# Attention over normalised channels: maxima from 128-row products, and small turns moved from VectorE to TensorE

## What was changed

The maxima products take all 128 rows of q and k where they took 64; the second 64 rows hold the low part of k and a copy of the high part of q. Only the first unit of every other group keeps 64 rows. The maxima and the column sums are turned by a product with an identity matrix on TensorE (`eye`, loaded at the start), and VectorE reads the result from PSUM; the eight transposes and the sum over the four quarters on VectorE go. The joining of the maxima, the reciprocals and the early output products move to other places in the order. In the first and the last weighing of a group the products go head by head, and ScalarE takes the first head's half as soon as that head is complete. The diff is cut to its core: the renamed semaphores are left out.

```diff
@@ -73,7 +73,7 @@
     UNITS = 2 * QT
     UNITS_BEFORE = 3
     JOIN_AT = MT - UNITS_BEFORE
-    WHOLE_AT, SUM_AT, QUADS_AT, RECIP_AT, SCALE_AT = 2, 0, 1, 2, 6
+    WHOLE_AT, SUM_AT, QUADS_AT, RECIP_AT, SCALE_AT = 2, 0, 1, 1, 6
     LO_AFTER = 3
     ALTERNATE = PROJ_STEPS + LO_AFTER + 1
@@ -99,7 +99,7 @@
     OUT_BANKS = (4, 5, 2, 3, 0, 1)
     EARLY_OUTS = 2
-    EARLY_AT = {STEPS - EARLY_OUTS * (KT - 1) + m: (m % EARLY_OUTS, m // EARLY_OUTS) for m in range(EARLY_OUTS * (KT - 1))}
+    EARLY_AT = {86: ((1, 0),), 87: ((1, 1),), 88: ((1, 2),), 90: ((1, 3),), 91: ((0, 0),), 92: ((0, 1),), 93: ((1, 4),), 94: ((0, 2),), 95: ((0, 3), (0, 4))}
     Q_SLOTS = 3
     SETS = (6, 10)
     SET_AT = (1, 4)
@@ -131,11 +131,10 @@
         stats = sb("stats", [P, A, KA * HALVES, 6])
         scalars = sb("scalars", [P, A, 11])
         half_max = sb("half_max", [P, 2, QT, 2])
-        neg_max = sb("neg_max", [P, SQUARE])
-        flipped = sb("flipped", [SQUARE, P])
+        neg_max = sb("neg_max", [P, 2 * QT])
+        eye = sb("eye", [P, P + SQUARE])
         turned = [sb(f"turned{s}", [2 * QT, P], F32R) for s in range(2)]
         part = sb("part", [P, SQUARE])
-        quads = sb("quads", [SQUARE, TURNS, SQUARE])
         compact = sb("compact", [SQUARE, SQUARE])
@@ -349,6 +348,7 @@
             load_x(0)
             sp.dma_start(avg[:], avg_in).then_inc(avg_here, 16)
+            sp.dma_start(eye[:], eye_in).then_inc(eye_here, 16)
             load_piece(0)
             load_piece(1)
             load_x(1)
@@ -366,8 +366,8 @@
                 g, t = s // MT, s % MT
                 if s + LOAD_BEFORE in PIECE_AT:
                     load_piece(PIECE_AT[s + LOAD_BEFORE])
-                if completed(s - 2) is not None:
-                    copy_hi(completed(s - 2))
+                if completed(s - 1) is not None:
+                    copy_hi(completed(s - 1))
                 if g > 0 and t == RECIP_AT:
                     store_recip(g - 1)
                 if g + 1 < G and t == JOIN_AT:
@@ -428,17 +428,40 @@
                 p, t, h = g // 2, u // 2, u % 2
                 wait(pe, max_done, g * UNITS + u)
+                high_only = u == 0 and g % 2 == 0
                 if u == 0:
                     pe.wait_ge(qk_hi_done, 2 * (4 * p + 3 + g % 2))
+                if u == (0 if g % 2 else 1):
+                    pe.wait_ge(qk_lo_done, 2 * (4 * p + 2))
+                    pe.wait_ge(copies_in[p % 2 * 4 + 2 + g % 2], 32 * (p // 2 + 1))
+                if u == 0 and g > 1:
+                    pe.wait_ge(neg_done, g)
+                if u == 1 + UNITS_BEFORE and g > 1:
+
+                    pe.wait_ge(recip_done, g - 1)
                 for i in range(2):
-                    mm = pe.matmul(banks[:, i, :], q[g % Q_SLOTS][OWN[i], i, 0, t * P:(t + 1) * P],
-                                   k[p % 2][OWN[i], i, 0, h * BANK:(h + 1) * BANK], start=True, stop=True)
+                    rows_of = OWN[i] if high_only else slice(0, P)
+                    mm = pe.matmul(banks[:, i, :], q[g % Q_SLOTS][rows_of, i, 0, t * P:(t + 1) * P],
+                                   k[p % 2][rows_of, i, 0, h * BANK:(h + 1) * BANK], start=True, stop=True)
                 mm.then_inc(rows_ready, 1)
+
+            def turn_maxima(g, bank):
+
+                pe.wait_ge(joined, g + 1)
+                pe.matmul(psum[0:2 * QT, bank, 0:P], neg_max[:], eye[:, 0:P], start=True, stop=True).then_inc(rows_turned, 1)
+
+            def add_quads(g, bank):
+
+                pe.wait_ge(part_done, g + 1)
+                pe.matmul(psum[0:SQUARE, bank, 0:SQUARE], part[:], eye[:, P:P + SQUARE], start=True, stop=True).then_inc(total_ready, 1)
             def scores(s):
                 g, t = s // MT, s % MT
                 p, half = g // 2, g % 2
                 keys = slice(t * P, (t + 1) * P)
+                if s == 0:
+
+                    pe.wait_ge(neg_done, 1)
                 if t == 0:
                     pe.wait_ge(qk_lo_done, 2 * (4 * p + 3 + half))
                     for m in (0, 1) if half == 0 else ():
@@ -465,17 +488,19 @@
                 g, t = s // MT, s % MT
                 if t == 0:
                     pe.wait_ge(v_lo_done, g // 2 + 1)
-                for c, probs in enumerate((p_hi, p_lo)):
-                    if c == 0:
-                        pe.wait_ge(p_hi_done, 2 * (s + 1))
-                    else:
+                pe.wait_ge(p_hi_done, 2 * (s + 1))
+
+                order = [(i, c) for i in range(2) for c in range(2)] if t in (0, MT - 1) else [(i, c) for c in range(2) for i in range(2)]
+                for i, c in order:
+                    if c == 1:
                         pe.wait_ge(p_lo_done, s + 1)
-                    for i in range(2):
-                        if t == 0 and c == 0:
-
-                            wait(pe, whole_done, 2 * g - 1 + i if g else 0)
-                        mm = pe.matmul(psum[:, VALUES + i, :], v_parts[g // 2 % 2][:, t, 2 * i:2 * i + 2, :].rearrange("p f d -> p (f d)"),
-                                       probs[:, s % SPLITS, i * BANK:(i + 1) * BANK], start=(t == 0 and c == 0), stop=(t == MT - 1 and c == 1))
+                    if t == 0 and c == 0:
+
+                        wait(pe, whole_done, 2 * g - 1 + i if g else 0)
+                    mm = pe.matmul(psum[:, VALUES + i, :], v_parts[g // 2 % 2][:, t, 2 * i:2 * i + 2, :].rearrange("p f d -> p (f d)"),
+                                   (p_hi, p_lo)[c][:, s % SPLITS, i * BANK:(i + 1) * BANK], start=(t == 0 and c == 0), stop=(t == MT - 1 and c == 1))
+                    if t == MT - 1 and (i, c) == (0, 1):
+                        mm.then_inc(first_head, 1)
                 mm.then_inc(pv_done, 1)
             def out_products(n, kt):
@@ -523,6 +548,9 @@
                     pe.wait_ge(qk_lo_done, 4)
                 if u < UNITS:
                     maximum_unit(0, u, rows_first)
+                if u == UNITS + 1:
+                    pe.wait_ge(eye_here, 16)
+                    turn_maxima(0, SCORES)
             for s in range(16 - CHUNKS_BEFORE, 0):
                 project_chunk(s + CHUNKS_BEFORE)
                 if s == 1 - 2 * UNITS_BEFORE:
@@ -537,6 +565,12 @@
                 chunk_first = s // MT > 0 and s % MT == WHOLE_AT
                 if not chunk_first:
                     scores(s)
+                if s % MT == JOIN_AT and s // MT + 1 < G:
+                    turn_maxima(s // MT + 1, ROWS)
+                if s % MT == QUADS_AT and s > MT:
+
+                    pe.wait_ge(max_done, min(s + UNITS_BEFORE + UNITS, G * UNITS))
+                    add_quads(s // MT - 1, ROWS)
                 if s < PROJ_STEPS:
                     project_chunk(s + CHUNKS_BEFORE)
                 if chunk_first:
@@ -546,8 +580,10 @@
                 if s == min(EARLY_AT):
                     pe.wait_ge(max_done, G * UNITS)
-                if s in EARLY_AT:
-                    out_products(*EARLY_AT[s])
+                for n, kt in EARLY_AT.get(s, ()):
+                    if (n, kt) == (0, 0):
+                        pe.wait_ge(recip_done, G - 1)
+                    out_products(n, kt)
                 if s >= LAG:
                     weigh(s - LAG)
             for s in range(STEPS - LAG, STEPS):
@@ -555,11 +591,14 @@
             pe.wait_ge(p_hi_done, 2 * STEPS)
+            add_quads(G - 1, SCORES + 1)
             for kt in range(KT - 1):
                 out_products(EARLY_OUTS, kt)
             for n in range(len(OUTS)):
                 wait(pe, y_done, n - len(OUT_BANKS) + 1)
+                if OUT_BANKS[n % len(OUT_BANKS)] == SCORES + 1 and n < len(OUT_BANKS):
+                    pe.wait_ge(recip_done, G)
                 for kt in range(KT - 1 if n <= EARLY_OUTS else 0, KT):
                     out_products(n, kt)
@@ -629,9 +668,12 @@
             def take_low(g):
-                act.wait_ge(pv_done, MT * (g + 1))
                 wait(act, whole_done, 2 * g)
                 for i in range(2):
+                    if i == 0:
+                        act.wait_ge(first_head, g + 1)
+                    else:
+                        act.wait_ge(pv_done, MT * (g + 1))
                     act.copy(low_half[OWN[i], :], psum[OTHER[i], VALUES + i, :]).then_inc(low_taken, 1)
             def split_hi(g):
@@ -781,22 +823,15 @@
             def join_halves(g):
                 dve.wait_ge(max_done, (g + 1) * UNITS)
-                wait(dve, flips, TURNS * g)
-                dve.tensor_reduce(neg_max[:, 0:2 * QT].rearrange("p (i t) -> p i t", i=2), half_max[:], AX.X, ALU.min).then_inc(joined, 1)
-
-            def turn_maxima(g):
-                dve.wait_ge(joined, g + 1)
-                wait(dve, neg_done, g)
-                for b in range(TURNS):
-                    rows_of = slice(b * SQUARE, (b + 1) * SQUARE)
-                    dve.transpose(flipped[:, rows_of], neg_max[rows_of, :]).then_inc(flips, 1)
-
-            def maxima_rows(g):
-
-                dve.wait_ge(flips, TURNS * (g + 1))
```

(64 more changed lines are left out.)

## What the kernel has to compute

```python
# x: (8, 768, 32, 32) float32; 12 heads of 64 channels; N = 1024 tokens
def layer(x, Wq, Wk, Wv, Wp):
    xn = group_norm(x, groups=32, eps=1e-5)           # per image
    q, k, v = (einsum('oc,bchw->bohw', W, xn).reshape(B, 12, 64, 1024) for W in (Wq, Wk, Wv))
    scores = einsum('bhdn,bhdm->bhnm', q, k) / sqrt(64)
    attn = softmax(scores, axis=-1)
    out = einsum('bhnm,bhdm->bhdn', attn, v).reshape(B, 768, 32, 32)
    return x + einsum('oc,bchw->bohw', Wp, out)
```

## The kernel as it stood

| | before |
|---|---|
| median of the runs | 497.02 us |
| the profiled execution, its time / its span on the slowest core | 496.49 / 494.9 us |
| TensorE matmul busy | 452.6 us (91%) |
| TensorE weight load busy | 334.9 us (68%) |
| VectorE busy | 365.6 us (74%) |
| GpSimd busy | 316.4 us (64%) |
| ScalarE busy | 286.8 us (58%) |
| TensorE in the chain that ended last | 75% of the span |
| VectorE busy, 210 to 250 us | 34.9 of 40 us |
| GpSimd busy, 210 to 250 us | 32.0 of 40 us |
| TensorE granted clock, 50 to 370 us | 1.00 |
| TensorE granted clock, 370 to 400 / 400 to 430 / 430 to 460 us | 0.89 / 0.94 / 0.94 |

### Profiler output for the unedited kernel

The page is one execution under the profiler, slowest core; times in us unless marked ns, Lnnn a source line. Parts: engine busy times, 40 slices in busy tenths (PEclk is TensorE's granted clock), DMA queues, the critical chain, the costliest instruction groups (busy, mean ns, idle before and its releaser), DMA issues.

```text
span 494.9 us, 7451 instructions; the slowest of 8 cores (492.3 to 494.9 us)
## 1 busy us (share of the span) xinstructions
PE 452.6 (91%) x1918; PEld 334.9 (68%) x1918; DVE 365.6 (74%) x499; ACT 286.8 (58%) x524; POOL 316.4 (64%) x149
## 2 busy tenths in 40 slices
PE   0689999999999999999999999999997978788997
PEld 0569988966766676666767667676664556577885
DVE  3776433069998988989998898998888999983111
ACT  0556311257767677776776767767775779873000
POOL 0539200037968679796897869887796979991600
PEclk9999999999999999999999999999997989998999
DMA  7463000011121111211111120013021111104444
GB/s 222 134 192 96 23 0 1 0 36 40 24 41 52 28 55 44 53 24 33 44 42 55 43 55 22 23 54 76 22 61 38 33 33 54 41 15 128 128 131 146
DMA packets 14488, 28.96 MB, mean 59 GB/s; under 512 B 2704, under 2 KB 2928, under 8 KB 14448
## 3 DMA queue, kind: packets, MB, share of 16 engines
q1 hardware_dynamic: 14448, 28.48, 20.8%
HBM read 18.94 MB, written 3.19 MB: 45 GB/s over the span
## 4 chain that ended last, share of the span: by engine, by line
PE 75%; issue 8%; DVE 6%; POOL 5%; ACT 4%; DMA 2%; DVEq 0%; SPq 0%; ACTq 0%; POOLq 0%
PE psum L477 18%; PE psum L405 17%; PE psum L460 14%; PE psum L422 10%; PE psum L487 9%; PE psum L434 7%; POOL p_lo L684 4%; DVE v L821 2%; DMA v<-in_x 2%; ACT p L626 1%; ACT low_half L635 1%; POOL v L694 1%; ACT p_hi L628 1%; DVE parts L807 1%; DVE scalars L759 1%
## 5 line engine op out<-in xcount | busy, mean ns | idle before, releaser
L684 POOL TENSOR_TENSOR p_lo<-p,p_hi 128x1024 fp32r<-128x1024 f32 x96 | 231.4, 2418 | 67.8 <-ACT p_hi L628 65.1
L626 ACT ACTIVATE p<-psum 128x512 f32<-128x512 f32 x192 | 116.1, 605 | 80.6 <-PE psum L460 80.2
L779 DVE TENSOR_REDUCE half_max<-psum 128x2 f32<-128x1024 f32 x96 | 117.0, 1219 | 61.0 <-PE psum L434 58.0
L807 DVE TRANSPOSE_TENSOR_REDUCE parts<-p 128x32 f32<-128x1024 f32 x96 | 118.7, 1237 | 3.9 <-ACT p L626 1.7
L628 ACT ACTIVATE p_hi<-psum 128x512 fp32r<-128x512 f32 x192 | 116.8, 608 | 0.0
L405 PE MATMUL psum<-xn,w_parts 128*128 128x512 f32 x432 | 111.8, 391 | 3.8 <-ACT xn L591 2.8
L460 PE MATMUL psum<-q,k 128*128 128x512 f32 x384 | 105.9, 398 | 0.6 <-DMA q<-turned 0.4
L405 PEld LDWEIGHTS psum<-xn,w_parts 128*128 128x128 f32 x432 | 80.6, 188 | 21.9 <-issue 5.1
L460 PEld LDWEIGHTS psum<-q,k 128*128 128x128 f32 x384 | 72.8, 191 | 18.8 <-issue 2.8
L477 PE MATMUL psum<-p_hi,v_parts 128*128 128x512 f32 x192 | 72.7, 451 | 12.8 <-DVE v L821 12.8
L477 PE MATMUL psum<-p_lo,v_parts 128*128 128x512 f32 x192 | 61.9, 404 | 5.2 <-POOL p_lo L684 5.2
(11 more groups left out here) (79 smaller groups left out, 435.0 us busy)
## 6 DMA issues: line engine op xcount, KB each, us to landing
raw_weights<-in_wqk SPq DMA_DIRECT2D x10, 384.0 KB, 4.1
v<-in_x SPq DMA_DIRECT2D x6, 512.0 KB, 9.1
k<-k SPq DMA_DIRECT2D x24, 128.0 KB, 2.3
q<-q SPq DMA_DIRECT2D x24, 128.0 KB, 2.3
recip_all<-recip_rows SPq DMA_DIRECT2D x24, 128.0 KB, 3.1
p<-in_x SPq DMA_DIRECT2D x12, 256.0 KB, 3.3
out<-p SPq DMA_DIRECT2D x12, 256.0 KB, 3.3
v<-in_wv SPq DMA_DIRECT2D x6, 384.0 KB, 3.6
```

The costliest lines, as they stand in the source:

```text
L626: act.activation(p32[:, s % P_SLOTS, place], psum[:, bank + i, :], ACT.Exp, scale=SCALE).then_inc(exp_done, 1)
L684: pool.tensor_tensor(p_lo[:, s % SPLITS, :], p32[:, s % P_SLOTS, :], f32(p_hi[:, s % SPLITS, :]), ALU.subtract).then_inc(p_lo_done, 1)
L779: dve.tensor_reduce(half_max[:, :, u // 2, u % 2], banks, AX.X, ALU.max, negate=True).then_inc(max_done, 1)
L807: dve.tensor_reduce(parts[:, t, :], p32[:, s % P_SLOTS, :].rearrange("p (c j) -> p c j", j=SQUARE), AX.X, ALU.add, apply_transpose=True).t ...
```

## Measured

New time over old: 1.0063, so slower.

| | before | after |
|---|---|---|
| median of 20 runs each | 497.08 us | 500.75 us |
| ratio, 95% interval | | 1.0063 (1.0043 to 1.0084) |
| the profiled execution, its time / its span | 496.49 / 494.9 us | 500.53 / 499.0 us |

The account below looks back on a forecast made before the run. TensorE was taken to set the pace from 90 to 370 us. Gains of 15.6 (bubbles), 7.5 (bank waits) and 1.5 us (last groups), less 5.5 for round trips, gave 19 us: 478 us, range 470 to 487.

Parts of the forecast that it names:

- the round trips: TensorE waiting for VectorE's joined maxima and sums, and before the rows bank is rewritten: 0.6 us a group, 5.5 us lost.
- The bubble around the 64-row products: Weighing products behind the maxima fall from 1.12 to 0.91 us: 0.2 us a unit, about 78 units, 15.6 us gained.
- The wait for the two banks at a group's start: 12.8 us over 11 groups; earlier copy out and less VectorE work return 0.85 us a group, 7.5 us over nine.
- The last three groups: Where GpSimd's low parts set much of the pace: only some 1.5 us gained, the output products after them nothing.
- The other side: Bubble comes from switching products and stays, round trips stall TensorE 1.5 us a group: about 503 us; slower by over 1%: 0.02.

## Looking back

### Why the prediction was wrong

The prediction was 478 us from a sum of 19 us gained; the kernel took 500.75 us, 0.6% more than before. Two steps failed. The gains were put at 24.6 us, and with both turns left on VectorE the change brings 9.2 (487.87 us). The cost of the round trips was put at 5.5 us, and the two turns on TensorE cost 12.9 together. The second is what makes the kernel slower than before; the first is the larger part of the 23 us between forecast and measurement.

**The main cause: turning the maxima on TensorE costs 13.6 us.** The changed kernel with the maxima turned back on VectorE, and joined there in their place of before, took 487.11 us for 500.75 (ratios to the kernel before 0.9807 and 1.0063); with the sums on VectorE in both, the maxima's turn costs 14.0 us (487.87 and 501.86 us). A group of eight steps takes 28.3 us with the maxima turned on VectorE and 29.5 with them turned on TensorE. The trace splits it, for the group at 212 us: 0.7 us in which TensorE waits for VectorE to reduce and join the last unit, 0.3 us from the product to the next one, and 0.1 us in the products behind it, 1.1 in all; every other group has 1.4. Before, TensorE went on to the next group's units while VectorE joined and turned out of SBUF, and from 130 to 430 us it waited once, for 0.4 us, for the turned maxima to arrive. Now TensorE is a link of that chain, with the bank that the next unit needs. With the product put 1 us later in the step the kernel still took 500.01 us, because the wait came back at the next unit. The four VectorE transposes of 0.2 us each that the product replaces had cost TensorE nothing there.

The term that failed here is that of 0.6 us a group for the new round trips, 5.5 us in all. It was an allowance without a row behind it, and it took the maxima and the sums together. The maxima's turn alone cost 1.2 us a group in the middle of the kernel, and 13.6 us over all 12 groups.

**The bubble around the 64-row products** (a lost product slot of 0.2 us a unit, 15.6 us). The lost slot was real and came back to the hundredth: 0.45 + 0.91 us for 0.43 + 1.12. The Trainium skill, "TensorEngine Tiling (Array Packing)", section "Key Properties", has it that switching between tiling modes drains TensorE; the trace agrees in so far as the slot is lost beside the 64-row products and gone without them, though no run here separates a drain from another cause. The conversion into time failed: 128 rows, with the copies they need one step earlier, brought 3.0 us (494.35 for 497.34). A group should have got 1.6 us shorter and got 0.7. At its start, where the additions of VectorE free the two banks, TensorE waited longer than before: the unit and the first weighing took 3.47 us instead of 2.78. And in two groups of eight a granted clock of 0.76 and 0.81 followed on that wait, and the group took 30.1 us. The prediction called VectorE over 90% busy at the shorter step and then charged nothing to the bubbles for it: that is the step that failed here.

**The wait for the two banks at a group's start** (0.85 us a group, 7.5 us). The products in order by head, with the moved output products, brought 6 us on top of the 128 rows (487.87 us, ratio 0.9819, against 0.9940), but not by the way that was forecast. The first head's earlier copy out brought nothing: TensorE waited 1.35 us for the first bank where it had waited 1.37, since VectorE was the one that came late. The order in which the two banks are wanted brought 0.2 us a group. The rest of the gain in the middle, 3.4 us in the slowest core, is that no group was slow any more, none of 64 on the eight cores where 14 of 64 had taken 30.1 us. The order by head is the only difference there; why the clock then held, with a first wait as long, is not shown. That the sum came near 7.5 is luck.

**The sums' turn** was counted with the costs. It was neutral: 487.87 us with both turns on VectorE, 487.11 with only the sums on TensorE. It costs TensorE about 1.5 us a group and saves it as much at the additions in the next step, where the wait of 1.4 us a group is gone.

**The last three groups** (1.5 us). From the ninth group's additions to the end it was 119.8 us before and 119.9 after. With the maxima on VectorE it was 117.0, so the other edits gained 2.8 us there, and the maxima's turn took them back.

**The other side.** The prediction's way to a slower kernel was that the bubble stays while the round trips cost 1.5 us a group, 503 us. Its time was near, half of its mechanism was not: the bubble went. What it had about right is the size of the round trips, 13.5 us for the 12.9 measured.

In numbers, from the medians: 128 rows with the earlier copies -3.0 us, order by head and output products -6, sums on TensorE -0.8 (no more than the noise), maxima on TensorE +13.6; together +3.8, and +3.7 was measured.

### What to carry to other kernels

Before a small operation moves from an engine that is busy to the one that sets the pace, ask whether the pacing engine ever waited for its result. Where it did not, moving it makes the pacing engine a link in a chain it used to run ahead of, and the price is the whole way round (last producer, product, reader that frees the bank), not the product. Here the change without the maxima's product is 1.9% faster than the kernel before, and with it 0.6% slower. And a saving in each step is worth only what the next engine's slack leaves of it: here VectorE was already the last to arrive at each group's start, and over half of the saving was lost there.

### What the runs showed of the hardware

- A pause of TensorE was paid twice. Behind a wait of 5 us for a DMA the granted clock was 0.51 for the next 7 us (the 1.2 GHz level), and four products took 1.71 us for 0.92. With 128-row maxima on their own, a wait of about 1.36 us at the start of every second group was followed by the lower clock in 14 of 32 cases (four groups on each of the eight cores), and such a group took 30.1 us for 28.5; the waits of 1.20 to 1.27 us in between never were. With the products in order by head, and a first wait as long, it fell in none of 32, though it did behind the next group's wait of 1.41 us.
- Around a turning product the stream of 128x512 products lost time beyond the wait. From its start to the start of the next product it took 0.31 us (128x8 by 128x128, float32, recorded as two instructions) or 0.23 us (128x32 by 128x32), and the five products behind it took 1.26 or 1.21 us for 1.13.
- Two 64-row products on the two halves of the rows were recorded as starting together, 4 ns apart, and yet saved no time: the pair took 0.43 us where two 128-row products take 0.45, and with the time lost around it 0.2 us more.
- A copy that SyncE issues stood behind a DMA that waited for another engine, and held up TensorE by 5 us, though what it reads had been complete for 7 us. One step earlier in SyncE's order was enough: those waits went, and with them 35 us (529.73 to 494.35 us).
